# The second layer in 14 slots of a step instead of nine, the top network five slots later

## What was changed

The 39 matmuls of the second layer go into slots 10 to 23 of a step, two each in slots 10, 14 and 19 and three in each of the others, instead of four or five in each of slots 10 to 18. The top network's three parts and ScalarE's four reads of their results go five slots later, so that they begin in slot 1 of the following step.

```diff
-L2_FROM, L2_SLOTS, TOP1, TOP2, TOP3 = 10, 9, 20, 23, 26
-R2, H1_AT, H2_AT, Y_AT = 21, 24, 27, 29
+L2_FROM, L2_SLOTS, TOP1, TOP2, TOP3 = 10, 14, 25, 28, 31
+R2, H1_AT, H2_AT, Y_AT = 26, 29, 32, 34
```

## The computation

```python
e = jnp.stack([tbl_f[ids[:, f]] for f in range(39)], axis=1)     # [2048, 39, 16]
X0 = Xi = e
for W in (W0, W1):                       # [39*39, 128], [39*128, 128]
    z = jnp.einsum('bmd,bnd->bdmn', X0, Xi).reshape(2048, 16, -1)
    Xi = jnp.einsum('bdp,po->bod', z, W)
    res.append(Xi)
z = jnp.sum(jnp.concatenate(res, axis=1), axis=-1)               # [2048, 256]
h = jnp.concatenate([z, dense_ctx], axis=1)
h = jnp.maximum(h @ W_top1 + b_top1, 0.0)                        # 512
h = jnp.maximum(h @ W_top2 + b_top2, 0.0)                        # 256
y = h @ W_top3
```

## Baseline

| | |
|---|---|
| median of 3 runs | 862.33 us (861.85 to 863.33) |
| profiled execution | 863.61 us, span 861.8 us, granted clock 0.98 |
| TensorE (PE) busy | 809.6 us, 94% |
| VectorE (DVE), ScalarE (ACT), GpSimd (POOL) busy | 560.8, 533.2, 524.2 us |
| second layer, L363 | 1,248 passes |
| waits of TensorE from 60 to 842 us: sums (L322) for a copy of x2t (L594) | 14.2 us, 19 times, longest 0.9 us |
| the same: transposes (L313) for the split of x (L586) | 10.6 us, 2 times, longest 9.1 us |
| the same: a sum (L322) for zl (L600) | 1.0 us, once |

### Its profile

How to read it: one execution, slowest core, us unless ns; L and a number is a source line. 1 busy time by engine, 2 the same in 40 slices (tenths; PEclk the granted TensorE clock), 3 DMA queues, 4 the chain that set the end, 5 groups by cost and what they waited for, 6 DMA issues and landing times.

```text
span 861.8 us, 13645 instructions
## 1 busy us (share of the span) xinstructions
PE 809.6 (94%) x4960; PEld 710.2 (82%) x4960; DVE 560.8 (65%) x946; ACT 533.2 (62%) x1033; POOL 524.2 (61%) x550
## 2 busy tenths in 40 slices
PE   4857899999999999999999999999999999999997
PEld 3636779898888889898888889898888889898886
DVE  4986776666667676666667676666667666666641
ACT  3775776665657576665667575665666575665640
POOL 6777777777777777777777675757667573000000
PEclk9966999999999999999999999999999999999999
DMA  7403212112121212112121112112121112011000
GB/s 161 133 7 83 53 24 67 24 23 69 23 68 23 54 23 67 23 29 62 23 68 24 54 24 63 23 37 53 23 67 23 55 23 61 16 39 39 17 1 1
DMA packets 64073, 37.66 MB, mean 44 GB/s; under 512 B 48681, under 2 KB 60235, under 8 KB 63958
## 3 DMA queue, kind: packets, MB, share of 16 engines
q1 hardware_dynamic: 46598, 32.30, 13.5%
q0 software_dynamic: 17408, 4.49, 6.7%
HBM read 21.00 MB, written 15.74 MB: 43 GB/s over the span
## 4 chain that ended last, share of the span: by engine, by line
PE 90%; DVE 6%; issue 1%; ACT 1%; DMA 1%; SPq 0%; DVEq 0%; ACTq 0%
PE mps L363 16%; PE zps L322 12%; PE x1ps L334 10%; PE x1ps L335 10%; PE x1ps L336 10%; PE gps L354 4%; PE gps L356 4%; PE gps L355 4%; PE zps L313 3%; PE mps L383 3%; PE x1ps L341 3%; PE mps L372 2%; DVE looked L539 2%; PE x1ps L331 2%; PE mps L373 2%; DVE x2t L594 1%
## 5 line engine op out<-in xcount | busy, mean ns | idle before, releaser
L268 POOL DMA_INDIRECT emb<-tbl_dram,ids_all x544 | 523.5, 962 | 194.6 <-issue 164.0
L453 ACT ACTIVATE zh<-zps 128x512 fp32r<-128x512 f32 x384 | 228.7, 595 | 192.9 <-PE zps L322 191.4
L600 DVE TENSOR_TENSOR zl<-zps,zh 128x512 fp32r<-128x512 f32 x384 | 263.0, 685 | 53.5 <-ACT zps L454 51.9
L619 DVE COPY gt<-gps 128x320 f32<-128x320 f32 x256 | 125.1, 489 | 161.0 <-PE gps L356 160.0
L454 ACT ACTIVATE zps<-zps 128x512 f32<-128x512 f32 x384 | 228.3, 594 | 0.0
L322 PE MATMUL zps<-x2t,sel 80*128 80x512 f32 x384 | 173.0, 452 | 15.2 <-DVE x2t L594 14.2
L363 PE MATMUL mps<-gt,w_sb 128*128 128x128 f32 x1248 | 161.2, 275 | 0.6 <-DVE gt L619 0.6
L363 PEld LDWEIGHTS mps<-gt,w_sb 128*128 128x128 f32 x1248 | 156.7, 191 | 4.7 <-DVE gt L619 0.8
L334 PE MATMUL x1ps<-zh,w0h 128*128 128x512 f32 x384 | 153.7, 400 | 0.0
L335 PE MATMUL x1ps<-zh,w0l 128*128 128x512 f32 x384 | 153.2, 399 | 0.0
L336 PE MATMUL x1ps<-zl,w0h 128*128 128x512 f32 x384 | 151.4, 394 | 0.0
(11 more groups left out here) (74 smaller groups left out, 769.8 us busy)
## 6 DMA issues: line engine op xcount, KB each, us to landing
xrows<-x SPq DMA_DIRECT2D x16, 960.0 KB
xdiag<-xrows SPq DMA_DIRECT2D x256, 40.0 KB
emb<-tbl_dram,ids_all POOLq DMA_INDIRECT x544
wt<-w_top_dram SPq DMA_DIRECT2D x2, 512.0 KB
gt<-w_first_dram SPq DMA_DIRECT2D x1, 384.0 KB, 5.5
gt<-dense_t_dram SPq DMA_DIRECT2D x3, 128.0 KB
gt<-w_second_dram SPq DMA_DIRECT2D x1, 320.0 KB
gt<-tbl_dram SPq DMA_DIRECT2D x5, 62.5 KB
```

What stands on the lines that cost most here:

```text
L268: pool.indirect_dma_start(emb[u][:, f, :], None, tables[f], bass.IndirectOffsetOnAxis(ap=ids_all[:, t, f:f + 1], axis=0)).then_inc(emb_in[ ...
L453: act.activation(zh[:, s % ZRING, :], src, ACT.Square).then_inc(zh_made, 1)
L600: dve.tensor_tensor(zl[:, s % ZRING, :], src, zh[:, s % ZRING, :], ALU.subtract).then_inc(zl_made, 1)
L619: dve.tensor_copy(gt[t % 2][:, :, g * GB:(g + 1) * GB], gps[a % 2][:, 0:GB * MX].rearrange("n (b m) -> n m b", b=GB)).then_inc(g_copied, 1)
```

## A guess before measuring

TensorE, busy for 94% of the span, was taken to bound the kernel, with only waits able to change. Lateness of 0.38 us more in 14 steps adds 5.3 us, the tail plus or minus 1 us: 867.5 us, between 860.5 and 870.5.

## On the chip

Change in run time: +0.69%.

The kernel after takes 868.49 us (median of 4 runs, 867.39 to 869.06) against 862.35 us before (861.85 to 863.33): a ratio of 1.0069, 95% interval 1.0057 to 1.0081. The change costs 6.1 us; 867.5 us was forecast, in a range of 860.5 to 870.5 us.

A forecast was written before the change was run, and what follows sets the result against it.

The forecast's parts named there:

- the first sum: Sum of slot 19: slot 18 covers its copy with six passes, not ten, so it comes 0.47 us late.
- the second sum: Sum of slot 20: 0.98 us late before; four more passes in slot 19 cut this by 0.44 to 0.54 us.
- the two sums behind them: Pair sums after the work of slots 20 and 21: 0.67 us replaces 1.06 us each; 0.28 and about 0.10 us late.
- the fourth: Last of the four pair sums at a step's end, behind slot 21's work: about 0.10 us late.
- 14 times 0.38 us: Lateness of 1.39 us per step against 1.01, in 14 steps with transposes and a second layer: 5.3 us more.
- the tail: After the last sum: moved work may fill waits or lengthen them, plus or minus 1 us.
- the prediction's own estimate: Only slot 20's 0.44 us gain counts, 14 times: 856.2 us; faster by over 0.2% had chance 0.16.

## Afterwards

### Why the prediction was right, and where it was off

**The main cause.** Four pair sums at the end of every step start only when VectorE has copied out transposes of the next tile, and the change took matmuls from in front of some of these sums. Their lateness, against the ordinary distance between starts, grew from 1.03 to 1.49 us per step, which is 0.46 of the 0.54 us by which a step became longer (48.39 to 48.93 us). With five instead of three matmuls in slot 18 alone the kernel took 863.0 us and not 868.5; with five in each of slots 18 to 21, in the same 14 slots, it took 847.4 us. Neither the 14 groups nor the later top network shows a cost of its own: 862.4 us before, less 14 times 1.03 us, is 847.9 us.

**Slots 18 and 19.** The prediction said that slot 18's lost four passes (0.44 us) uncover a copy that was just covered, and that slot 19's gained four take the same off the next wait. Both came so: the first sum went from 0.03 to 0.47 us late, the second from 0.98 to 0.54 us. This pair cancels, but the idle time shown does not: it fell by 0.45 us at the second sum (0.75 to 0.30 us) and rose by only 0.23 us at the first.

**Slots 20 and 21.** The halves of the top network's first layer (1.06 us each) were replaced by 0.67 us of second layer. The prediction put the two sums behind them 0.28 and 0.10 us late; they were 0.32 and 0.16 us late. The term that was mis-sized most is the fourth: a sum behind a group of these two-pass matmuls starts about 0.08 us before the group's nominal end (six passes of 0.111 us are 0.67 us, but the sum follows 0.59 us after the first), so it could have started earlier than was reckoned, and the copy held it up longer.

**The sum over the kernel.** The forecast was 14 times 0.38 us, 5.3 us, with plus or minus 1 us for the tail (862.3 and 5.3 us make 867.6 us, not 867.5); 6.1 us was measured. That these lie so close is in part luck. A step became longer by 0.54 us and not by 0.38 us, which 14 times would be 7.6 us; 0.08 us of it lies outside these four sums and was not traced further. The tail became 2.3 us longer, more than the 1 us it was given, but the first step that has a second layer, which the prediction did not set apart, became 2.6 us shorter, as its top network went to the step behind it. Between the two profiled executions, the kernel after also gained 1.3 us ahead of that step, where both have stretches at half the granted clock in different places.

**Why idle time misled.** Before, the one visible wait of 0.75 us per step invited the thought that more matmuls in slot 19 would fill it, and slot 19 got them; that alone, by the prediction's own estimate (14 times 0.44 us), would have given about 856 us. The prediction counted lateness from starts, 0.98 us for that wait, and looked at the slack of the neighbours. After, lateness of 0.32 and 0.16 us shows no bracket at all. The Trainium skill, page "Perfetto Trace Analysis", section "Tensor Engine Instruction (MATMUL, LD_WEIGHTS)", says that the end of a matmul is an estimate of the profiler and not an observation; the trace agrees, as one matmul is shown to last beyond the start of the next, and so a sum 0.98 us late shows 0.75 us of idle time.

**Why the copies were late.** VectorE works in its program order. The transposes of the second turn are shown to end at 438.90 us, but their copy starts at 441.47 us, behind a copy of `gt` that had to wait for the products with the embeddings (`gps`), which end at 441.03 us; ahead of that copy of `gt` VectorE was idle for 1.39 us. So the copies are tied to TensorE's own progress, and work of TensorE's in front of a sum hides the copy only if it stands behind those products. The Trainium skill, page "PSUM — Partial Sum Buffer", section "Engine vs sequencer instructions", calls VectorE's queue strictly first in, first out; the trace agrees, by these 2.6 us. Putting the copy ahead of the others in its slot, with nothing else changed, gave 844.7 us and left 1.2 us of waits where there had been 10.6 us.

### What to carry to other kernels

Work that fills an engine's slots evenly is not what counts: here a matmul hid a wait only between the release of the other engine's work and the instruction that needs its result, so compare the work that covers each wait before and after, the waits that just did not happen included. Read lateness from distances between starts against the same pair elsewhere, for the idle column can fall while the time rises. And before moving fill-in work, look at what the late instruction stands behind on its own engine; here moving the copy to the front of its slot was worth 24 us against the kernel after.

### What was not expected of the hardware

With the later top network alone, and the second layer in its nine slots, three sums at the end of a step wait for copies, one after the other. In two steps of its profile these waits were followed by about 3 us at half the granted clock, 1.2 GHz instead of 2.4 GHz. Windows around one of them: busy us and instructions of TensorE's matmuls and weight loads, VectorE, ScalarE and GpSimd, the granted clock, DMA share and GB/s.

```profile
303.00:306.50 3.50, 2.17 (x11) 1.39 (x10) 3.21 (x6) 1.67 (x3) 2.61 (x3) 1.00 0.29 42
306.80:309.80 3.00, 3.00 (x9) 2.41 (x8) 0.69 (x1) 2.33 (x5) 2.39 (x3) 0.50 0.44 68
310.50:314.00 3.50, 3.50 (x23) 3.16 (x22) 3.21 (x7) 2.18 (x4) 2.60 (x3) 1.00 0.10 7
```

Before the fall TensorE was busy 2.17 of 3.50 us. From the sum of slot 20 to that of the next step, the two steps with such a dip took 51.78 us (301.17 to 352.95) and 51.80 us (754.95 to 806.75) instead of 50.23 us. Together that is 3.1 us, enough for the 2.7 us by which the profiled execution (889.68 us) went beyond the expected 887 us. The three other executions took 891.0 to 894.0 us, at mean granted clocks of 0.973 to 0.979 against 0.983. Other steps with the same waits kept the full clock; what sets them apart was not found out.

In the kernels before and after, the steps from the third on agree with each other within 0.02 us, so no such dip lies there. Ahead of them, behind the start of the kernel (its first 82 us), each profile has one. Before, the same three waits at the end of the first step (sums at 105.57, 108.83 and 110.62 us) were followed by a granted clock of 0.50 from 111.2 to 114.5 us, and the second sum after the last of these came 3.92 us behind it. After, the same waits (105.75, 109.02 and 110.81 us) were followed by a clock of 1.00, and that sum came after 2.41 us; this profile has its 0.50 from 99.8 to 102.6 us, where the one before has 1.00. So such dips are part of the difference between these two profiles; how much of the 6.1 us between the medians they make is not known.
